# Four conditioned transformer layers: split start loads, a moved table load, maxima's parts by a maximum, no idle matmuls, a new order

### What does this kernel compute?

```python
def _L0_cond_ref(x, c, positions, ...):
    mod = (c @ ada_w.T + ada_b)[:, None, :]
    sh_msa, sc_msa, g_msa, sh_mlp, sc_mlp, g_mlp = jnp.split(mod, 6, axis=-1)
    h = modulate(rmsnorm(x, norm1_w), sh_msa, sc_msa)
    qkv = (h @ qkv_w.T).reshape(B, N, 3, H, D)          # 16 heads of 8
    q, k = rmsnorm(q, q_norm_w), rmsnorm(k, k_norm_w)
    q_r, k_r = apply_rope3d(q[..., :ROPE_DIM], k[..., :ROPE_DIM], positions)
    ...
    attn = jax.nn.softmax(jnp.einsum('bnhd,bmhd->bhnm', q, k) * scale, axis=-1)
    x = x + g_msa * (o @ proj_w.T + proj_b)
    h2 = modulate(rmsnorm(x, norm2_w), sh_mlp, sc_mlp)
    return x + g_mlp * (jax.nn.silu(h2 @ w1.T) * (h2 @ w3.T) @ w2.T)
# _L1: causal attention, gelu MLP;  _L2: 4 key/value heads, gelu MLP
# _L3: two MLPs (ssm, ff) in place of attention and MLP
```

### Which lines change?

It does six things.

- The load of layer 0's modulation weights is split: the two chunks that the first normalisation uses come first, the other four later. The row vectors are split likewise: the query and key norm weights first, the rest behind. The position load moves ahead of the weights.
- `modcol` computes only the first shift and scale; the others of layer 0 join those of the later layers in `mods`, and `modulations` takes a range of places.
- The Exp table load leaves the `sines` stage and becomes a stage of its own (`exp_table`) behind `build`.
- In `max_parts` the copy to bf16 (a multiplication by 1.0) becomes a maximum of the maxima with themselves.
- GpSimd's first `gated` stage waits for the first set of maxima's parts.
- `WARM` and the matmuls of no use go; the `heat` stage is rewritten, and its table is empty. Most tables of the order change by small steps; two lines of them are shown.

```diff
-    8: [605, 617, 644, 644, 650, 655, 655, 683, 683, 699, 711, 711, 711, 720, 720, 720, 720],
+    8: [605, 616, 644, 644, 650, 656, 656, 683, 683, 698, 711, 712, 713, 720, 726, 726, 729],
...
-FOLD_LAG = [4, 2, 3, 4, 6, 3, 6, 3, 3]
+FOLD_LAG = [4, 2, 3, 4, 6, 5, 6, 5, 3]
...
-WARM = {8: 2}
-
-HEAT = [0, 0, 0, 0, 0, 0]
+
+HEAT = {}
...
-    (('gates', 1), 17), (('mods',), 15), (('build',), 14), (('heat', 5), 15), (('split', 0, 0), 16),
+    (('gates', 1), 17), (('mods',), 15), (('build',), 15), (('exp_table',), 15), (('split', 0, 0), 16),
...
-        if stage[0] in WARMED and stage[1] in WARM:
-            plan[point].append(("warm", *stage))
...
-            sp.dma_start(wada[0][:, :, :], t_in["wada0"].rearrange("p (c f) -> p c f", f=D)).then_inc(ld_ada[0], 16)
+            sp.dma_start(pos[:, :].rearrange("p (t c) -> p t c", c=3),
+                         t_in["pos"].rearrange("(t p) c -> p t c", p=128)).then_inc(ld_pos, 16)
+            ada0 = t_in["wada0"].rearrange("p (c f) -> p c f", f=D)
+            sp.dma_start(wada[0][:, 0:2, :], ada0[:, 0:2, :]).then_inc(ld_ada_first, 16)
             sp.dma_start(col[:, :], t_in["col_vecs"]).then_inc(ld_col, 16)
             sp.dma_start(wqkv[0][:, :, :], t_in["wqkv0"].rearrange("p (c f) -> p c f", f=D)).then_inc(ld_qkv[0], 16)
-            sp.dma_start(pos[:, :].rearrange("p (t c) -> p t c", c=3),
-                         t_in["pos"].rearrange("(t p) c -> p t c", p=128)).then_inc(ld_pos, 16)
-            sp.dma_start(row[:, :], bass.AP(tensor=t_in["row_vecs"].tensor, offset=0,
-                                            ap=[[0, 128], [1, ROW_VECS]])).then_inc(ld_row, 16)
+            sp.dma_start(row[:, QKW0:], bass.AP(tensor=t_in["row_vecs"].tensor, offset=QKW0,
+                                                ap=[[0, 128], [1, 2 * D]])).then_inc(ld_qk_row, 16)
+            sp.dma_start(wada[0][:, 2:6, :], ada0[:, 2:6, :]).then_inc(ld_ada[0], 16)
+            sp.dma_start(row[:, 0:QKW0], bass.AP(tensor=t_in["row_vecs"].tensor, offset=0,
+                                                 ap=[[0, 128], [1, QKW0]])).then_inc(ld_row, 16)
...
                 pool.wait_ge(gates_ready, l // 2 + 1)
+                if l == 0:
+
+                    pool.wait_ge(nmax_ready, 1)
...
+                elif s[0] == "exp_table":
                     table_ahead(ACT.Exp)
...
-                    link(nc.vector.tensor_scalar(hi, found, 1.0, None, ALU.mult))
+                    link(nc.vector.tensor_tensor(hi, found, found, ALU.max))
...
-                    modulations(slice(0, 1), 1)
+                    modulations(0, 1, 1)
...
-                    dve.wait_ge(ld_row, 16)
+                    dve.wait_ge(ld_qk_row, 16)
...
-                    pe.wait_ge(ld_ada[0], 16)
+                    pe.wait_ge(ld_ada_first, 16)
                     pe.wait_ge(ld_cond, 16)
-                    for k, chunk in enumerate((0, 1, 3, 4)):
-                        last = mm(smax[0][:, k:k + 1], wada[0][:, chunk, :], cond[:, :], start=True, stop=True)
+                    for k in range(2):
+                        last = mm(smax[0][:, k:k + 1], wada[0][:, k, :], cond[:, :], start=True, stop=True)
                     last.then_inc(mods_full, 1)
...
-                    for l in range(1, LAYERS):
+                    for l in range(LAYERS):
                         pe.wait_ge(ld_ada[l], 16)
                         for k, chunk in enumerate((0, 1, 3, 4)):
-                            last = mm(smax[0][:, 4 * l + k:4 * l + k + 1], wada[l][:, chunk, :], cond_silu[:, :], start=True, stop=True)
+                            if l or k >= 2:
+                                last = mm(smax[0][:, 4 * l + k:4 * l + k + 1], wada[l][:, chunk, :], (cond_silu if l else cond)[:, :],
+                                          start=True, stop=True)
...
-                elif s[0] == "warm":
-
-                    before = [k for k in ORDER[:ORDER.index(s)] if k[0] == "max"]
-                    pe.wait_ge(smax_free, len(before))
-                    for _ in range(WARM[s[2]]):
-                        mm(smax[len(before) % MAX_BANKS][:, :], ident16[:, :], lay["k"][:, 0, 0:4, :].rearrange("k p m -> k (p m)"),
-                           start=True, stop=True)
```

More of the change, by code:

```diff
@@ L107 @@
 CHAIN_AT = {
[7 rows of a table removed]
[7 rows of a table added]
 }
-TICK_AT = [54, 90, 126, 162, 214, 237, 276, 305, 404]
+TICK_AT = [54, 90, 126, 162, 214, 237, 276, 305, 405]
 MAX_AT = [
[1 row of a table removed]
[1 row of a table added]
     [58, 58, 62, 62, 66, 66, 70, 70, 74, 74, 78, 78, 79, 79, 90, 90],
[1 row of a table removed]
[1 row of a table added]
     [129, 129, 134, 134, 138, 138, 142, 142, 145, 145, 150, 150, 154, 154, 162, 162],
[2 rows of a table removed]
[2 rows of a table added]
     [228, 228, 231, 231, 238, 238, 240, 240, 243, 243, 245, 245, 249, 249, 250, 250],
[2 rows of a table removed]
[2 rows of a table added]
 ]
 TICK_BATCH = 2
-FOLD_LAG = [4, 2, 3, 4, 6, 3, 6, 3, 3]
+FOLD_LAG = [4, 2, 3, 4, 6, 5, 6, 5, 3]
 REP_AT = {
[L135 to L140, removed]
+    2: [185, 185, 186, 189, 189, 190, 190, 192],
+    3: [222, 223, 225, 230],
+    4: [245, 248, 252, 266],
+    5: [362],
+    6: [388],
+    7: [393, 393, 399],
@@ L141 @@
 }
 REP_START = {
-    ('k', 0): 30, ('q', 0): 34, ('k', 1): 38, ('k', 2): 24, ('k', 3): 42, ('k', 4): 44, ('q', 1): 40, ('k', 5): 45,
-    ('k', 6): 48, ('k', 7): 51, ('q', 2): 43, ('q', 3): 57, ('q', 4): 74, ('q', 5): 95, ('q', 6): 106, ('q', 7): 105,
-}
-WARM = {8: 2}
-HEAT = [0, 0, 0, 0, 0, 0]
+    ('k', 0): 30, ('q', 0): 34, ('k', 1): 35, ('k', 2): 24, ('k', 3): 39, ('k', 4): 36, ('q', 1): 38, ('k', 5): 45,
+    ('k', 6): 48, ('k', 7): 47, ('q', 2): 43, ('q', 3): 57, ('q', 4): 74, ('q', 5): 95, ('q', 6): 108, ('q', 7): 107,
+}
@@ L159 @@
-    (('gates', 1), 17), (('mods',), 15), (('build',), 14), (('heat', 5), 15), (('split', 0, 0), 16),
+    (('condition',), 0), (('stats', 0), 0), (('norm', 0, 0, 0), 2), (('stats', 1), 4), (('modcol',), 4),
+    (('hT', 0, 0, 0), 4), (('norm', 1, 0, 0), 6), (('hT', 1, 0, 0), 6), (('angles',), 8), (('sines',), 10),
+    (('qk_rows', 0), 10), (('qk_rows', 1), 12), (('qk_scale', 0), 12), (('rope', 0), 12), (('qk_scale', 1), 14),
+    (('rope', 1), 14), (('qk_rms',), 14), (('qk_unit', 0), 14), (('qk_unit', 1), 14), (('gates', 0), 14),
@@ L160 @@
+    (('gates', 1), 17), (('mods',), 15), (('build',), 15), (('exp_table',), 15), (('split', 0, 0), 16),
     (('split', 1, 0), 16), (('mid', 0, 0), 18), (('mid', 1, 0), 18), (('evacuate',), 20), (('v', 0, 0), 53),
-    (('zeros', 1), 8), (('gated', 0), 59), (('bias', 0, 0, 0), 59), (('bias', 1, 0, 0), 61), (('gated', 1), 59),
-    (('gated', 2), 61), (('gated', 3), 78),
+    (('zeros', 1), 8), (('gated', 0), 54), (('bias', 0, 0, 0), 61), (('bias', 1, 0, 0), 68), (('gated', 1), 57),
+    (('gated', 2), 63), (('gated', 3), 76),
@@ L163 @@
 ]
-WARMED = ("oT", "out", "hT", "up", "down", "split", "v", "ssm", "ssm_out")
 def chain_stages(m):
@@ L208, in put @@
             plan[point].append(("bias", *stage[1:]))
-        if stage[0] in WARMED and stage[1] in WARM:
-            plan[point].append(("warm", *stage))
+        if HEAT.get(stage, 0):
+            plan[point].append(("heat", *stage))
     for s, p in START_AT:
@@ L252, in rank @@
 def rank(s):
+    if s[0] == "heat":
+        s = s[1:]
     if s[0] == "max":
@@ L431, in program @@
         ld_cond, ld_pos, ld_col, ld_row, ld_sel = sem("ld_cond"), sem("ld_pos"), sem("ld_col"), sem("ld_row"), sem("ld_sel")
+        ld_ada_first, ld_qk_row = sem("ld_ada_first"), sem("ld_qk_row")
         ld_ada = [sem(f"ld_ada{l}") for l in range(LAYERS)]
@@ L740, in stage @@
                     wait_full(act, *s)
-                    act.wait_ge(mod_ready, 1 if l == 0 else 2)
+                    act.wait_ge(mod_ready, 1 if (l, w) == (0, 0) else 2)
                     nc.scalar.activation(hT[m][:, 0:n], bank(*s)[:, 0:n], ACT.Identity, bias=mod_shift[:, l, w:w + 1],
@@ L827, in angles, with modulations @@
                                         ALU.add).then_inc(angles_ready, 1)
[L829 to L834, removed]
-                dve.wait_ge(mod_step, count)
[L836 to L839, removed]
+            def modulations(first, end, count):
+                flat = "p l w c -> p (l w c)"
+                nc.vector.tensor_tensor(mod[:, :, :, :].rearrange(flat)[:, 2 * first:2 * end], smax[0][:, 2 * first:2 * end],
+                                        col[:, MODB0 + 2 * first:MODB0 + 2 * end], ALU.add).then_inc(mod_step, 1)
+                dve.wait_ge(mod_step, count)
+                m = mod[:, :, :, :].rearrange("p l w c -> p (l w) c")[:, first:end, :]
+                scales, shifts = [a[:, :, :].rearrange("p l w -> p (l w)")[:, first:end] for a in (mod_scale, mod_shift)]
+                nc.vector.scalar_tensor_tensor(scales, m[:, :, 1], 1.0, col[:, NW0 + first:NW0 + end], ALU.add, ALU.mult)
```

(17 more changed lines are left out.)

### What does the profiler show before the change?

How to read it: one execution, slowest core, us unless ns; L and a number is a source line. 1 busy time by engine, 2 the same in 40 slices (tenths; PEclk the granted TensorE clock), 3 DMA queues, 4 the chain that set the end, 5 groups by cost and what they waited for, 6 DMA issues and landing times.

```text
span 240.6 us, 6064 instructions; the slowest of 8 cores (235.2 to 240.6 us)
## 1 busy us (share of the span) xinstructions
PE 199.7 (83%) x2360; PEld 132.7 (55%) x2360; DVE 147.5 (61%) x392; ACT 140.2 (58%) x292; POOL 46.0 (19%) x96
## 2 busy tenths in 40 slices
PE   0592996999999889799798899998879768995945
PEld 0492741766766566576576676666459532342613
DVE  4569779697889975355777985881533548602031
ACT  6483572588788648555254557779754531584231
POOL 3546196000000103000141120332401000000021
PEclk9995598699999999999889999999965955599799
DMA  5898000000000000000000000000000000000000
GB/s 115 258 300 271 3 1 1 3 3 1 3 3 3 3 0 6 0 3 0 4 0 3 3 3 3 3 3 3 0 0 0 3 0 0 5 1 0 3 1 11
DMA packets 6174, 6.19 MB, mean 26 GB/s; under 512 B 1709, under 2 KB 5122, under 8 KB 6018
## 3 DMA queue, kind: packets, MB, share of 16 engines
q1 hardware_dynamic: 6146, 5.81, 8.4%
HBM read 5.67 MB, written 0.07 MB: 24 GB/s over the span
## 4 chain that ended last, share of the span: by engine, by line
PE 64%; DVE 17%; issue 7%; ACT 6%; POOL 3%; DMA 2%; SPq 1%; DVEq 0%; ACTq 0%; POOLq 0%
PE o_acc L1129 11%; PE spare L1248 10%; PE smax L1080 8%; PE st L1109 6%; DVE nmax L888 6%; PE spare L1295 4%; PE spare L1259 3%; PE spare L1210 2%; PE spare L1062 2%; PE st L1104 2%; DMA wada<-in_wada 2%; POOL rstd L622 2%; PE spare L1270 2%; PE spare L1195 2%; PE smax L1168 2%
## 5 line engine op out<-in xcount | busy, mean ns | idle before, releaser
L888 DVE TENSOR_REDUCE nmax<-smax 128x1 f32<-128x512 f32 (+3 forms) x144 | 78.0, 594 | 16.1 <-PE smax L1080 9.2
L675 ACT ACTIVATE probs<-st 128x512 f32<-128x512 f32 x120 | 64.9, 593 | 11.8 <-PE st L1109 7.3
L1080 PE MATMUL smax<-kx,qx 64*128 64x512 bf16 (+3 forms) x144 | 41.3, 383 | 3.7 <-DVE nmax L888 2.6
L1129 PE MATMUL o_acc<-probs,vx 128*9 128x128 f32 x960 | 39.1, 278 | 1.2 <-POOL probs L651 0.9
L622 POOL TENSOR_TENSOR rstd<-ve,minus_half 128x1 f32<-128x1 f32 (+1 forms) x17 | 10.4, 609 | 127.8 <-DVE ve L856 81.7
L1109 PE MATMUL st<-qx,kx 64*128 64x128 bf16 x416 | 32.5, 219 | 0.2 <-ACT probs L675 0.2
L1129 PEld LDWEIGHTS o_acc<-probs,vx 128*9 128x9 f32 x960 | 19.7, 90 | 11.6 <-issue 2.5
L1109 PEld LDWEIGHTS st<-qx,kx 64*128 64x128 bf16 x416 | 21.0, 95 | 5.0 <-ACT probs L675 1.7
L1080 PEld LDWEIGHTS smax<-kx,qx 64*128 64x128 bf16 x144 | 11.6, 95 | 21.7 <-DVE nmax L888 9.6
L867 DVE TENSOR_TENSOR x<-spare,x 128x128 f32<-128x128 f32 (+1 forms) x16 | 5.2, 324 | 24.6 <-PE spare L1295 18.3
L1248 PE MATMUL spare<-parts,lay_k 128*128 128x128 bf16 (+2 forms) x114 | 17.9, 289 | 2.2 <-ACT parts L764 0.8
(11 more groups left out here) (136 smaller groups left out, 290.4 us busy)
## 6 DMA issues: line engine op xcount, KB each, us to landing
wada<-in_wada SPq DMA_DIRECT2D x4, 384.0 KB, 9.4
row<-in_row_vecs SPq DMA_DIRECT2D x1, 1024.0 KB, 8.3
wqkv<-in_wqkv SPq DMA_DIRECT2D x3, 192.0 KB, 8.4
wup<-in_wup SPq DMA_DIRECT2D x2, 256.0 KB, 6.8
wdown<-in_wdown SPq DMA_DIRECT2D x2, 256.0 KB, 7.6
wup<-in_wup SPq DMA_DIRECT2D x1, 341.0 KB
qx<-max_rows SPq DMA_DIRECT2D x18, 4.0 KB
x<-in_x SPq DMA_DIRECT2D x2, 128.0 KB, 2.8
```

The lines of the kernel that those rows point to most:

```text
L675: nc.scalar.activation(probs[:, v % PROB_SLOTS, :], st[v % ST_BANKS][:, :], ACT.Exp, scale=SCALE).then_inc(exp_done, 1)
L888: nc.vector.tensor_reduce(nmax[:, n % NMAX_SLOTS, c:c + 1], smax[i % MAX_BANKS][:, 0:max_keys(j)], AX.X, ALU.max, negate=True).then_inc(sm ...
L1080: last = mm(smax[i % MAX_BANKS][:, 0:n], qx[l % 2][rows_, h % PLACES, q_slice(j)], kx[l % 2][rows_, k_place(l, h), 0:n], start=True, stop= ...
L1129: last = mm(o_acc[VW * r:VW * r + HD + 1, 128 * g:128 * g + 128], vx[l % 2][:, H * kt + R * g + r, :], probs[:, v % PROB_SLOTS, 128 * r:12 ...
```

### How fast was the old version?

| | before |
|---|---|
| time, median of 3 runs | 243.62 us (243.3 to 250.82) |
| profiled execution, own time | 242.32 us |
| its span on the slowest core (spans of the 8 cores) | 240.6 us (235.2 to 240.6) |
| TensorE matmul busy | 199.7 us (83%) |
| VectorE busy | 147.5 us (61%) |
| ScalarE busy | 140.2 us (58%) |
| GpSimd busy | 46.0 us (19%) |
| chain that ended last, shares of the span | PE 64%, VectorE 17%, issue 7%, ScalarE 6%, GpSimd 3%, DMA 2% |
| mean granted TensorE clock of that core | 0.894 of full speed |

### What happened to the run time?

Run time went up by 2.3%.

The changed kernel is slower: 249.68 us median (247.81 to 250.15, 4 runs) against 243.49 us (4 runs), a ratio of 1.0228 with a 95% interval of 1.0172 to 1.0285. The ratio compares the fast runs of both kernels and isn't the quotient of the two medians. That the kernel is slower is clear of noise; whether by more than 2% is not.

What follows compares the result with a forecast made beforehand. The start was taken as one chain, with TensorE the limit from the first scores on. Gains of 3.5 us at the start (perhaps 0.5 more), zero at the end and 0.3 in the middle gave 239.3 us, range 236.5 to 242.5.

Steps and rivals of the forecast that it cites:

- the copy of the maxima: At the start, on VectorE beside busy GpSimd: the first copy falls from 1.84 us to about 0.2, gaining 1.6 us.
- the step that TensorE is the limit from the first scores on: From the first scores on TensorE limits, so what the start saves should move everything behind it.
- The weights' split load: Start, first product: first third lands at 5.8 to 6.6 us instead of 7.0, half the passes; gain about 1.6 us.
- the 3.5 us that were summed for the start: Start of the kernel: load and passes 1.6 us, hidden Exp table load 0.3 us, copy of the maxima 1.6 us.
- The tail: At the end: removing idle matmul pairs (0.85 us each pair) and slower passes about cancel; zero, within 1 us.
- The way that was named as the strongest to a slower kernel: Tail's clock falls for good, costing 4 us, while reordered loads make a later stage wait and undo the start: 246 us.
- The new order of the middle: Middle of the kernel: the reordering couldn't be priced; counted as a gain of 0.3 us.

### Why was the prediction wrong?

The prediction was 239.3 us with a range of 236.5 to 242.5, a small gain; measured were 249.68 us, a ratio of 1.0228 [1.0172, 1.0285] to before.

In what follows, a set is the maxima of eight heads of one tile; a job is the attention of one tile in one layer and needs two sets; the tail is what follows the last job. Means of four cores are over cores 4 to 7.

**The main cause.** GpSimd's products of weights and gates now wait for the first set of the maxima's bf16 parts, and in the new order they run on without a break, some 10.9 us from about 37.6 to 48.5 us on one core. VectorE's first operation on the second set's parts needs 0.17 us; it comes 3.9 us into that run and is held off to its end, 7.0 us on every core. The scores wait for these parts, so TensorE stands still for 6.2 to 6.3 us, and the first job ends at 60.6 us instead of 53.3 (means of four cores). Either half of it undone brings the time back: without GpSimd's wait the kernel took 242.86 us, with one GpSimd addition of 0.7 us moved back between the products of two layers 242.79 us, both no different from before. With the wait kept and the products cut into four runs between the sets it took 241.49 us. And the kernel before with the wait and the change's order of GpSimd alone, nothing else of it, took 246.93 us (two runs), with 6.9 us for the operation; with the wait alone it took 240.64 us, with 0.2 us for it.

**The step that failed** is the one on the copy of the maxima: that the first copy, 1.84 us beside a busy GpSimd, would fall to 0.2 us and give 1.6 us. The first set's operation did fall to 0.16 us. But the prediction took the price for that of one place in time, and put GpSimd's new wait at nothing without a reason: eleven microseconds of products don't vanish. They moved under the next set and held it off for 7.0 us, where 1.6 us were to be gained. The 1.84 us were the sign of it, a wait of an 8-element operation to the end of GpSimd's run. With it failed the step that TensorE is the limit from the first scores on, so that all that the start saves would be kept: at the second set TensorE waited for VectorE. Nor was 1.84 us the price on each core: in the profile of the kernel before, the first set's copy took 1.9 to 2.8 us on three cores and 0.2 to 0.4 us on five, and the row came from one of the three. With the multiplication put back the changed kernel took 249.76 us and the operation 7.0 us: the form is worth nothing. The Trainium skill (SBUF — State Buffer, Who interferes with whom) says that of two such instructions of VectorE and GpSimd the one that issues second is blocked until the first finishes. The trace agrees that the small one is blocked, but for longer: it waited through 15 further GpSimd instructions, and here the measurement decides.

**The weights' split load** was predicted right at its own place, and its gain didn't last. The load landed 0.85 us earlier (6.15 against 7.00 us, where 5.8 to 6.6 were estimated), the first product took 1.02 us instead of 1.85, and the queries and keys were scaled 2.4 us earlier (21.1 against 23.5 us) where 1.9 us were summed. Yet the first maximum was reduced at 31.7 us against 31.5. The new order puts one more product stage of keys and one of queries ahead of the first maximum: TensorE does 36 layout matmuls before it on core 5, against 21. Some of it comes back, as the later maxima of the set wait less (first parts at 37.6 against 38.1 us). With the products in four runs, where no set was held off, the first job ended at 52.5 us against 53.3. So 0.8 us are left of the 3.5 us that were summed for the start, of which the copy's 1.6 us weren't there to be had on these four cores.

**The tail** was counted as zero, within 1 us, and was 1.9 us longer: from the last job's end to the end of the span 23.8 us against 21.9 (means of four cores). Without the idle matmuls the granted clock of the tail was 0.61 on core 5 against 1.00, where 1.00 is 2.4 GHz and 0.50 is 1.2 GHz. The chain of waits on the changed kernel's slowest core has, in its second line, the eight down-projection passes that took 0.95 us in the tail before and 1.88 us at an earlier place:

```profile
230.76 2.08 PE spare L1279 x8
232.84 2.01 PE spare L1304 x8
```

The way that was named as the strongest to a slower kernel, this clock, did happen, but at half the price that was named and not as the main cause: with the idle matmuls put back the changed kernel still took 249.28 us. Taking them away did about cancel, as counted. Put back, they made the tail 23.5 us, only 0.3 us shorter: on core 5 they took 5.2 us of its chain, against 3.0 us in the kernel before. The other 1.6 us of the 1.9 go with a clock that fell in the tail with the idle matmuls in place too, to 0.86 to 0.93 on the eight cores, where it was 0.92 to 1.00 before. A core of the kernel before with GpSimd's wait alone had 0.86 there and took 23.7 us for the tail, as the changed kernel's cores at 0.86 did with the idle matmuls put back (23.7 to 23.8 us). What placed that fall in the tail stays open.

**The new order of the middle** was counted as a gain of 0.3 us. From the first job's end to the last one's it took 162.4 us in the changed kernel against 160.5 before, and between 160.5 and 161.7 in the runs with the new order and without the 7 us. From the end of the third job to that of the fourth it is 25.0 us instead of 22.6 in every kernel with the new order; the two jobs ahead of it give back 1.1 us (29.2 instead of 30.3). What in the order costs this wasn't tried.

### What carries over to other kernels?

A short VectorE operation on SBUF that costs a microsecond or two beside a busy GpSimd is a warning about every place where the two may meet, not a price of that one operation: before GpSimd's work is moved, look where its whole run will lie and which small operations on the chain fall under it. Cut such a run into pieces that fit between those operations, and let each piece wait for one of them. And follow a gain at the start to the first stage that is shared by all, as the order behind it may spend it.

### What did the runs show of the hardware?

- VectorE's operation on 8 elements per partition was held off through an unbroken run of GpSimd products of 0.41 us each, with two additions of 0.72 us among them, for up to 7.3 us, on eight cores of eight; GpSimd went on at its pace. Reductions of VectorE from PSUM beside it kept their 0.7 us.
- A break of 0.08 us in GpSimd's run, some 1.7 us ahead of the request, decided between 0.27 us and 7.0 us for the operation. The point within a product (0.18 or 0.30 us into it) did not. An addition without a break, 1.1 to 2.0 us ahead, did not let it through on any of eight cores. With the break 7.2 to 7.4 us ahead it was held on 16 cores of 16 (two runs); in the kernel before, with the break 6.1 to 7.0 us ahead, five cores were let through in 0.2 to 0.4 us and three were held for 1.9 to 2.8 us, and 6.1 us is among both. What decides there stays open.
- Idle matmuls that keep the clock up can cost about what they give: with them the changed kernel's tail had a granted clock of 0.86 on core 5 and took 23.7 us, 5.2 us of it theirs, without them 0.61 and 24.0 us. Nor did they hold the clock at 1.00: in the kernel before with GpSimd's wait alone, which has them, it was 0.86 to 1.00 over the tail on the eight cores, and the tail took 23.7 to 21.5 us.
